# A Mamba-like mixer and a switch MoE on one core: GpSimd's work within a turn in another order

## What was changed

The rotation's sum and the product with dt, which had steps of their own ("gate" and "end"), become part of the step "rotate", right behind the rotation's two products. The norm's power and shift keep their step "out" and so come behind them. The four indirect stores move from the step "mix" to the step "norm", the first of a turn. No instruction is added, taken out or changed, and the other engines' order is unchanged.

```diff
@@ project_stage (GpSimd)
                 rot_chain.link(nc.gpsimd.tensor_tensor(val, val, cos, ALU.mult))
                 rot_chain.link(nc.gpsimd.tensor_tensor(val_swap, val_swap, sin, ALU.mult))
-
-            def rotate_sum():
                 rot_chain.link(nc.gpsimd.tensor_tensor(val, val, val_swap, ALU.add))
                 rot_chain.end()
-
-            def times_dt():
                 pool.wait_ge(dt_ready.sem, dt_ready.upto(s))
                 nc.gpsimd.tensor_tensor(v_in[:, s.par], val, dt[:, s.par], ALU.mult).then_inc(v_ready.sem, 1)
 
-            return {"rotate": rotate, "gate": rotate_sum, "end": times_dt}
+            return {"rotate": rotate}
@@ scatter_stage (GpSimd)
-            return {"mix": scatter}
+            return {"norm": scatter}
```

## The computation

```python
fused = xc @ in_proj_w                        # xc: rms norm, causal convolution of 4 taps, silu
dt_raw, v, gate_raw = jnp.split(fused, 3, axis=-1)
dt = jnp.clip(softplus(dt_raw + dt_bias), 0.001, 2.0)
gate = jax.nn.sigmoid(gate_raw)
v_in = _rope(v) * dt                          # v1*cos - v2*sin, v1*sin + v2*cos
L = jnp.clip(jnp.cumsum(-dt by chunk), -20.0, 0.0)
chunk_out = jnp.exp(L_st) * jnp.cumsum(jnp.exp(-L_st) * v_in by chunk)
final = chunk_out + carries * jnp.exp(L)      # carries: from chunk to chunk
out = (head_mix of final) * gate @ out_proj_w
x = _layernorm(residual + out)
routes = jnp.argmax(softmax(x @ switch_w + switch_b))   # one expert of 8 per token
```

## Baseline

| | us |
|---|---|
| Time, median of 3 (lowest to highest) | 1191.37 (1190.42 to 1193.44) |
| Profiled execution, its own time | 1192.23 |
| Span of its profile | 1190.4 |
| TensorE busy | 981.7 (82%) |
| VectorE busy | 803.9 (68%) |
| ScalarE busy | 545.1 (46%) |
| GpSimd busy | 525.8 (44%) |

### Its profile

How to read it: one execution, slowest core, us unless ns; L and a number is a source line. 1 busy time by engine, 2 the same in 40 slices (tenths; PEclk the granted TensorE clock), 3 DMA queues, 4 the chain that set the end, 5 groups by cost and what they waited for, 6 DMA issues and landing times. The chain is left out here.

```text
span 1190.4 us, 17777 instructions
## 1 busy us (share of the span) xinstructions
PE 981.7 (82%) x5212; PEld 766.8 (64%) x5213; DVE 803.9 (68%) x1852; ACT 545.1 (46%) x775; POOL 525.8 (44%) x490
## 2 busy tenths in 40 slices
PE   2699889979897998996377988787538899999996
PEld 2466677757676776775233544455438899999996
DVE  4667786868788686874479899998424455545554
ACT  2455545454544555451165655554214344444441
POOL 2164536272634436272246677899511222222222
PEclk9899999989999999998578988887759999999999
DMA  7100000000000000000440000000146511111110
GB/s 240 24 1 15 1 16 1 15 1 6 8 5 11 0 15 0 15 1 0 144 145 1 0 1 18 18 18 23 45 140 203 174 34 35 35 35 34 35 35 5
DMA packets 31284, 46.17 MB, mean 39 GB/s; under 512 B 4925, under 2 KB 25022, under 8 KB 30976
## 3 DMA queue, kind: packets, MB, share of 16 engines
q1 hardware_dynamic: 21632, 31.48, 9.0%
q0 software_dynamic: 3408, 8.43, 1.9%
q10 hardware_dynamic: 6192, 5.68, 1.9%
HBM read 34.39 MB, written 11.05 MB: 38 GB/s over the span
## 5 line engine op out<-in xcount | busy, mean ns | idle before, releaser
L2081 PE MATMUL moe_hidden<-l_buffers,xres 128*128 128x128 f32 x1248 | 150.1, 280 | 0.5 <-ACT xres L2012 0.5
L2081 PEld LDWEIGHTS moe_hidden<-l_buffers,xres 128*128 128x128 f32 x1248 | 146.7, 197 | 0.9 <-ACT xres L2012 0.9
L2090 PE MATMUL moe_out<-l_buffers 128*128 x624 | 141.0, 379 | 0.0
L2090 PEld LDWEIGHTS moe_out<-l_buffers 128*128 128x128 f32 x624 | 115.6, 190 | 14.2
L1780 PE MATMUL l_bank<-l_buffers 128*128 128x512 f32 x192 | 102.1, 683 | 18.2 <-DVE l_buffers L1594 6.7
L2018 ACT ACTIVATE l_buffers<-l_buffers 128x1024 f32<-128x1024 f32 x39 | 41.2, 1057 | 159.4 <-DVE l_buffers L2036 159.4
L508 POOL TENSOR_TENSOR l_buffers<-l_buffers 128x512 f32<-128x512 f32 x32 | 76.8, 2401 | 81.2 <-DVE l_buffers L832 80.9
L1982 POOL TENSOR_TENSOR l_buffers<-l_buffers 128x1 f32<-128x1 f32 x39 | 22.2, 568 | 188.0 <-DVE l_buffers L2052 188.0
L742 DVE SCALAR_TENSOR_TENSOR l_buffers<-l_bank,l_buffers 128x511 f32<-128x511 f32 (+2 forms) x120 | 89.1, 748 | 20.6 <-ACT l_buffers L579 17.7
L1780 PEld LDWEIGHTS l_bank<-l_buffers 128*128 128x128 f32 x192 | 41.1, 222 | 67.7 <-issue 53.6
L2012 ACT COPY xres<-l_buffers 128x2048 f32 x39 | 73.8, 1891 | 18.3 <-issue 17.7
(11 more groups left out here) (271 smaller groups left out, 2321.3 us busy)
## 6 DMA issues: line engine op xcount, KB each, us to landing
l_buffers<-in_w SPq DMA_DIRECT2D x16, 1024.0 KB, 6.3
l_buffers<-slots ACTq DMA_DIRECT2D x39, 129.0 KB, 2.2
xres<-in_x SPq DMA_DIRECT2D x1, 3584.0 KB, 16.1
l_buffers<-in_w_in SPq DMA_DIRECT2D x1, 1160.0 KB, 8.4
l_buffers<-in_tables SPq DMA_DIRECT2D x1, 1032.0 KB, 6.5
l_buffers<-l_buffers SPq DMA_DIRECT2D x8, 128.0 KB, 2.2
l_split<-l_own_hi SPq DMA_DIRECT2D x8, 128.0 KB
l_split<-l_own_lo SPq DMA_DIRECT2D x8, 128.0 KB
```

What stands on the lines that cost most here:

```text
L2081: ins = mm(hidden_t[s.par][:, f * P:(f + 1) * P], w1_now[:, s.par, k * FF + f * P:k * FF + (f + 1) * P], x_t[:, s.par, k], start=(k == 0), ...
L2090: ins = mm(outs[s.par][:, 0:D], h_t[:, s.par, f], weights[:, bass.ds(e * EXPERT_COLS + (KD * FF + f * D), D)], start=(f == 0), stop=(f == ...
```

## Expected

The prediction took a mixer ring through GpSimd, ScalarE and back as the bound: 4.8 to 5.6 us added, 2.4 gained, part given back, leaving 1 to 1.5 us over six turns, 6 to 9 us. It forecast 1198 us, range 1186 to 1206.

## On the chip

Change in run time: +1.5%.

The kernel took 1209.67 us with the change (median of 4 runs, 1209.20 to 1211.88) against 1191.55 us before (median of 4, 1190.42 to 1193.44): 18.1 us slower, a ratio of 1.0153 with a 95% interval from 1.0132 to 1.0173. The prediction, 1198 us in a range up to 1206, had the direction and missed the size: 18.1 us where 6.6 (1198 less 1191.4) was forecast.

What follows compares the result with a forecast made beforehand.

Steps and rivals of the forecast that it cites:

- the ring: Mixer: a chain through GpSimd, ScalarE and back sets the end; 8.0 us lie from shift to growth product.
- net of 2.4 to 3.2 us: Mixer turn with stores: lengthening after the stores' gain, before anything is given back by VectorE.
- sum and dt product in front of the power: GpSimd, mixer: both operations, off the ring before, now lie on it, adding 4.8 us unstretched or 5.6 as measured.
- stores off the ring: GpSimd, between growth product and scan's end: taking the stores out gives 2.4 us (780.38 less 777.95).
- given back by VectorE: Mixer turn: power already waits for VectorE's variance, and decays then run beside stores; leaves 1 to 1.5 us a turn.
- The stores fit into the gap: GpSimd, shift to growth product: stores, about 6.0 us, fit in the 8.0 us of waiting for ScalarE.
- The rival way to a faster kernel: VectorE's own turn limits, its rows shorten: a turn loses 1.5 to 2 us, near 1181 us; chance of faster 0.22.

## Looking back

### Why the direction was right and the size wrong

**The main cause, outright.** The change took the rotation's sum and the product with dt out of a stretch in which GpSimd was waiting for ScalarE anyway, and put them on the ring that sets the turn: rotation, power, shift, ScalarE's normed rows and exponential, growth product, VectorE's scan, the end of the scan, and the next rotation. Over six turns the time from rotation to power grew from 35.8 to 60.5 us, 24.7 us, of a total lengthening of 19.3 us. Moved alone, with the stores left in their old place, these two operations cost 28.6 us (1221.47 beside 1192.91 us); in one turn of that kernel VectorE's variance, for which the power waits, was ready at 809.16 us, and the power started behind the two operations at 813.87. The other half of the change, the four indirect stores at the head of the turn, was to pay for part of that and brought 3.6 us net in the same six turns. In another pair of kernels, which both have the stores at the head and in which the end of the scan also waits for VectorE's swap, the place of the two operations was worth 18.5 us (1222.70 against 1204.17 us); there the variance was ready at 811.14 us, and the power started at 815.85.

**How far the loss can be divided.** The halves do not add up: 28.6 us and 18.3 us alone, 18.1 us together. In a kernel that already had the stores at the head, moving the sum and the dt product cost nothing more (1209.67 us, where the stores' move alone took 1211.19). With the stores moved alone the power of one turn started 20.14 us after the growth product, behind a late variance, where before it was 17.75; and behind the shift the sum, the dt product and the stores filled 10.78 us, where the stretch had been 6.51. In the changed kernel the power started after 21.92 us, but the stretch behind the shift was 6.52 again. So 18.1 us is the price of the change as a whole, and how much of it a half is charged depends on which one is moved first.

The forecast was a sum of three terms for a turn, the last of them what it took off its net of 2.4 to 3.2 us. Beside them stands what the six turns measured in the mean (us; a minus is a gain):

| term | forecast | measured |
|---|---|---|
| sum and dt product in front of the power | 4.8 to 5.6 | 5.2 |
| stores off the ring | -2.4 | -0.6 |
| given back by VectorE | -1.4 to -1.7 | -1.4 |
| a turn | 1 to 1.5 | 3.2 |

**The ring and the price of the two operations: right.** The forecast said that the sum and the dt product lay off the ring before and would cost 4.8 to 5.6 us on it. In one turn of the changed kernel the power started 9.81 us after the rotation (at 804.56 and 794.75), where it was 4.96 us in the like turn before. Over the six turns this stretch grew by 24.7 us, while the waits for the variance in it shrank from 7.0 us to 0.7; without these waits it grew by 31.0 us, 5.2 us a turn.

**The stores come off the ring and give 2.4 us: the step that failed.** The end of the scan did start earlier, by 11.7 us over the six turns, all of it in the four turns in which the stores had stood there; the forecast counted the gain in all six. But 8.1 of the 11.7 us were lost at once in front of the rotation, in waits of 2.0 us for VectorE's swap, in five turns where before it had been one. That leaves 3.6 us, 0.6 us a turn where the sum had 2.4, and this is nearly the whole gap between the forecast and the measurement.

The forecast followed the stores only as far as the end of the scan; it did not ask what VectorE does while they are issued. At that time VectorE chooses an expert in small operations and then makes the swap. Beside the stores three of these operations took 0.19 to 0.22 us each; with the end of the scan in the stores' place they took 1.67, 1.22 and 0.99 us. The Trainium skill, SBUF — State Buffer, section "Who interferes with whom", says that a VectorE instruction with two inputs in SBUF contends with a GpSimd instruction that reads SBUF, and that reductions do not; the trace agrees, the reduction between them kept its 0.19 us. With the stores moved alone, the power of one turn started 2.4 us later than in the like turn before, not earlier. With a wait added to that kernel, so that the end of the scan began behind the swap, an operation of the choice that had taken 1.67 us was back at 0.19, and the kernel took 1204.17 us where the stores' move alone took 1211.19 (ratios to the kernel before of 1.0105 and 1.0160, with intervals that overlap at their edge; six turns took 191.3 and 199.2 us). Putting the swap ahead of the choice in the changed kernel did not mend it: the rotation's products then held up the rest of the choice (2.29 and 2.32 us for operations that took 0.24 and 0.18), and the kernel took 1218.58 us.

**The stores fit into the gap: right.** In the changed kernel the growth product still waits for ScalarE behind the stores, 0.5 to 2.7 us in four of five turns and not at all in one. They fit because the other half had emptied the gap, as the forecast had it.

**VectorE gives part of it back: right in size, for one of its two reasons.** The first reason, that the power had waited for the variance before, held: those waits shrank by 6.3 us over the six turns. The second, that VectorE's decays would no longer run beside wide GpSimd operations, brought little that can be seen. Their widest operation took 3.35 and 3.34 us in two turns before and 1.23 in the like turns after, but from the end of the shift to the next growth product these two turns took 7.97 and 6.51 us before and 7.97 and 6.52 after. From the power's start to the next growth product the six turns gained 1.9 us, and no run shows how much of that came from the decays. With the 6.3 us it makes 8.2 us, 1.4 us a turn. That the size of this term came out is partly luck.

**The rival way to a faster kernel, VectorE's own turn as the limit: it did not come about.** In one turn VectorE was busy for 26.94 of 28.00 us before, and for 28.22 of 33.00 us after: it became idler and the turn longer, so its busy time does not limit the changed kernel. That it did not limit the kernel before is not shown by this; there the power waited for VectorE's variance in five of the six turns, 7.0 us in all.

### What to carry to other kernels

Before work is moved into an engine's idle stretch, list what now fills it, and what the work that leaves it will stand in front of at its new place. On GpSimd, ask also what VectorE runs at that moment: indirect stores beside VectorE's small two-input operations left them at 0.19 to 0.22 us here, and a wide GpSimd operation in their place held them for 1 to 1.7 us, so taking work off GpSimd's lane can lengthen VectorE's. Follow a gain past the first operation that starts earlier, to the next wait: here 11.7 us gained at the end of the scan were 3.6 us at the rotation. And where a change has two halves, measure each alone: here each was a loss by itself, and together they lost no more than the smaller one.

### What was not expected of the hardware

Small VectorE rows are a gauge of contention: the same 128x32 operation took 0.19 us beside indirect stores and 1.67 us beside a 128x1024 GpSimd operation, ending as that operation ended (790.22 and 790.18 us in the changed kernel). It goes the other way too. The first of the four stores took 2.88 us when it was issued behind the start of a VectorE scan of 2.29 us (793.11 and 792.82 us in the kernel with the sum and the dt product moved alone), where it took 1.06 us with VectorE idle (841.94 us in the kernel before). The shift, 0.20 us by itself, took 2.05 beside such a scan, and both ended at 792.97 us in the kernel before. And an added wait made a kernel faster: with the stores at the head of the turn, some 3 us more of waiting on GpSimd in each turn shortened six turns by 7.8 us (199.17 to 191.34).
